# Finding codes in f16, a mix that reads PSUM, a pre-scaled receptance and one product for both weighted parts

## The chip, the cores and the metric

One Trainium2 chip, the same program on its 8 cores, each with its own part of the input. No core talks to another. The metric is the device time of the slowest core, in microseconds (us).

## The reference, cut to what matters

The input is x (4, 2048, 256). A layer norm is followed by a recurrent attention and a product-key feed-forward, and the result is `x + s * silu(ffn(xn))`:

```
xprev = pad(xn)[:, :T];  xx = xprev - xn
xxx = xn + xx * time_maa_x                      # the mix
...
k = k * exp(w * mk)
S = S * exp(w) + (S kk) b + v k ;  y = S r      # per token and head, a scan
bonus = (r * k * time_faaaa).sum(-1) * v        # per head of 16 channels
...
v1, i1 = top_k(s1, 10) ; v2, i2 = top_k(s2, 10) # 64 keys on each side, 8 heads
vals, best = top_k(v1 + v2, 10)                 # of the 10 x 10 pairs
expert = (i1 * 64 + i2)[best]                   # the code of each pick
h = gelu(x . W_down[expert]) * softmax(vals) ;  out = h . W_up[expert]
```

A code is i1 * 64 + i2 with 64 keys on each side, a whole number from 0 to 4095.

## The kernel before, in words

**Scan.** Each core runs 8 segments side by side. A round is 16 steps (j), a tile of the feed-forward is two rounds, 32 steps (jt 0 to 31), 128 tokens; there are 16 rounds and 8 tiles, so 256 steps. A step is a closed loop: VectorE multiplies the state by the key (`t_kk`, L1695), TensorE sums over the head (`ps_u`, two matmuls at L1735), VectorE multiplies by `behind` (L1701) and adds `t_dvk` (L1712) into the `ring`. GpSimd (POOL) makes `t_dvk` (L798, L804) from the ring's last state, and between that the products of the readout (L766, L773), the values times keys (L752) and small roots.

**What sets the order.** Every engine's instructions stand in an order that is written out by hand. On VectorE a step has three places for other work: `beside` (between L1695 and L1701, while TensorE multiplies), `between` (L1701 to L1712) and `after` (behind L1712). Tables at the top of the file (KEYS_AT, PAIRS_AT, CODES_AT, PAIR_UP_AT, DIFF_AT, EXPERTS_AT, TIMES_..._EARLY) say at which jt and in which place (0, 1, 2) each piece runs. Semaphores count finished pieces; the chain `cb` counts the links of the picks. Before step 0 there is a ramp, round -1, in which the picks of tile 0 and the projection of round 0 run with three slots jt to a j and no scan.

**What the change touches.**
- The picks of a tile run one tile ahead of its experts. `first_eight` (L1273), `strike_out` (L1278, L1280), `next_eight` (L1285) and `next_places` (L1290) find the best 16 of a row; for the keys by quarters of four rows, for the 27 candidate pairs of each of 8 heads in two quarters. The struck-out rows of the pairs lie in `cand2`, four rows that both quarters use in turn. `pair_up` (L1319) makes the pairs' sums (`cand`) and their codes (`candi`), in f32.
- `differences` (L1326, L1328) makes the differences for the softmax and the places as floats. `codes_match` (L1333) compares 10 places with 27 numbers for two heads at once (540 f32), `codes_pick` (L1338) multiplies by the codes, `codes_sum` (L1342) sums. That is four times each in a tile, at jt 22, 24, 25 and 26.
- The experts' weights: for each of 8 chunks of a tile ScalarE makes low one-hots `oh_e`, and VectorE multiplies them by the two halves of the weight, `times_first_part` (L1416) and `times_second_part` (L1419). The first runs in `beside` at jt 5, 16, 18, 21 and in `between` at 8, 12, 23, 31; the second in `after`, but at 21. TensorE's `weights` reads both.
- The mix: `a_shift` (L1168, L1170) at j 1 of each round. The bonus: `a_kfin` (L1234, L1238) at j 13 makes r * fa * k, two instructions with a scalar for each partition.

## Time and profile before

| what | value |
|---|---|
| median of 3 runs (range) | 1204.29 us (1203.36 to 1207.13) |
| the profiled execution's own time | 1201.96 us |
| its span, slowest core (all cores) | 1200.2 us (1192.3 to 1200.2) |
| busy: PE, PEld, DVE, ACT, POOL | 1026.7, 814.2, 1046.7, 750.7, 870.4 us |
| chain that ended last, by engine | DVE 42%, PE 28%, POOL 13%, issue 7%, ACT 6%, DMA 3% |
| DMA, mean over the span | 45 GB/s |

PE is TensorE's matmuls, PEld its weight loads, DVE is VectorE, ACT ScalarE, POOL GpSimd. The chain is followed back from the last instruction to what released each one. The span is between the first and the last instruction; the time of the execution also holds a little around it. PEclk is the clock that TensorE was granted, as a share of its upper level (2.4 GHz); the lower level, 1.2 GHz, is 0.5. The first steps of the scan start some 80 us into the span; the last 72 us are an end stage that the change does not touch.

### The profile page before, as it was taken

To read this page: it belongs to the slowest core of one execution; us is meant where nothing else is said; L and a number is where in the kernel's file an instruction comes from. 1 tells how busy PE (TensorE), PEld (TensorE's weight loads), DVE (VectorE), ACT (ScalarE), POOL (GpSimd) and SP (SyncE) were. 2 spreads that over 40 slices of the span, in tenths; PEclk is the share of its full clock that TensorE was granted. 3 is DMA by queue.
4 is the path that set the end of the run, shared out by engine and by line. 5 is a ranking of instruction groups with operands and counts; after the bars stand their busy time and mean duration, and the time that the engine had idled before them with its cause. 6 is when DMAs were issued, how large, how long until landed. Compare 5 with 4: busy or idle time off the path is not lost.

```text
span 1200.2 us, 22819 instructions; the slowest of 8 cores (1192.3 to 1200.2 us)
## 1 busy us (share of the span) xinstructions
PE 1026.7 (86%) x7326; PEld 814.2 (68%) x7326; DVE 1046.7 (87%) x3485; ACT 750.7 (63%) x1744; POOL 870.4 (73%) x1160
## 2 busy tenths in 40 slices
PE   3558899998999899998999899989999898987873
PEld 2436677786777677776778677767777676865752
DVE  3878799999999999999999999999999998576448
ACT  1355674876757775867577675777497667764111
POOL 0025779788987889787988888788978799778400
PEclk9666799999999999999999999999999999999976
DMA  9310101011010101010110101010101010012341
GB/s 306 115 41 1 36 21 46 26 29 35 17 48 9 45 20 46 25 43 21 39 33 16 49 12 47 15 42 22 42 25 43 22 34 25 17 37 55 119 123 35
DMA packets 80983, 53.53 MB, mean 45 GB/s; under 512 B 51808, under 2 KB 77536, under 8 KB 80224
## 3 DMA queue, kind: packets, MB, share of 16 engines
q1 hardware_dynamic: 80864, 52.08, 15.3%
q8 instruction: 58, 0.95, 0.3%
q14 instruction: 61, 0.50, 0.1%
HBM read 41.77 MB, written 10.29 MB: 43 GB/s over the span
## 4 chain that ended last, share of the span: by engine, by line
DVE 42%; PE 28%; POOL 13%; issue 7%; ACT 6%; DMA 3%; DVEq 0%; SPq 0%; POOLq 0%; ACTq 0%
PE ps_h L1735 10%; PE ps_a L1735 7%; PE ps_u L1735 7%; DVE ring L1712 5%; DVE t_kk L1695 5%; DVE ps_u L1701 4%; POOL t_dvk L798 3%; POOL t_dvk L804 3%; PE ps_f L1735 3%; POOL zr L773 3%; DVE topi L1290 2%; DVE scores L1278 2%; POOL zr L766 2%; DMA x_ff<-in_x 2%; DVE topi L1280 2%
## 5 line engine op out<-in xcount | busy, mean ns | idle before, releaser
L798 POOL TENSOR_TENSOR t_dvk<-ring,decay 128x384 f32<-128x384 f32 x256 | 234.3, 915 | 137.7 <-DVE ring L1712 137.5
L1735 PE MATMUL ps_u<-t_kk,cst 128*128 128x384 f32 x512 | 229.5, 531 | 73.9 <-DVE t_kk L1695 71.9
L1701 DVE TENSOR_TENSOR ps_u<-ps_u,behind 128x384 f32<-128x384 f32 x256 | 142.5, 557 | 67.4 <-PE ps_u L1735 67.0
L773 POOL TENSOR_TENSOR zr<-ring,r_t 128x256 f32<-128x256 f32 x252 | 191.2, 774 | 0.0
L1735 PE MATMUL ps_f<-zr,cst 128*128 128x192 f32 x1024 | 185.8, 329 | 2.2 <-DVE zr L1459 2.2
L804 POOL TENSOR_TENSOR t_dvk<-t_dvk,vk 128x128 f32<-128x128 f32 x256 | 169.3, 661 | 24.8 <-POOL t_dvk L798 0.9
L1735 PEld LDWEIGHTS ps_f<-zr,cst 128*128 128x128 f32 x1024 | 168.7, 190 | 16.9 <-issue 4.2
L1735 PEld LDWEIGHTS ps_u<-t_kk,cst 128*128 128x128 f32 x512 | 85.3, 194 | 125.3 <-DVE t_kk L1695 114.5
L905 ACT ACTIVATE oh_a<-iota_e,neg_hi 80x128 f16<-80x128 f16 x512 | 161.8, 387 | 0.0
L1712 DVE TENSOR_TENSOR ring<-ps_u,t_dvk 128x384 f32<-128x384 f32 x256 | 140.2, 547 | 5.0 <-issue 0.5
L1695 DVE TENSOR_TENSOR t_kk<-ring,ps_k 128x384 f32<-128x384 f32 x256 | 139.9, 547 | 4.1
L1735 PEld LDWEIGHTS ps_h<-xh,wdown 128*128 128x128 f32 x1024 | 130.6, 202 | 16.2 <-ACT gh L1057 5.2
L1735 PE MATMUL ps_h<-xh,wdown 128*128 128x128 f32 x1024 | 135.4, 289 | 0.9 <-ACT gh L1057 0.3
L1735 PE MATMUL ps_h<-wup,gh 128*128 128x256 f32 x512 | 128.0, 399 | 0.0
L1735 PEld LDWEIGHTS ps_h<-wup,gh 128*128 128x128 f32 x512 | 102.9, 203 | 24.1 <-issue 3.0
L766 POOL TENSOR_TENSOR zr<-ring,k_fin 128x64 f32<-128x64 f32 (+1 forms) x192 | 114.0, 609 | 0.0
L752 POOL TENSOR_TENSOR vk<-vk,k_fin 128x256 f32<-128x256 f32 x128 | 96.1, 765 | 1.1 <-DVE k_fin L1234 1.1
L910 ACT ACTIVATE oh_a<-oh_a 80x512 f16<-80x512 f16 x128 | 80.6, 630 | 4.1
L1735 PE MATMUL ps_a<-xf,cst 128*128 128x64 f32 (+2 forms) x576 | 73.1, 283 | 6.9 <-DVE xf L1193 5.0
L1735 PEld LDWEIGHTS ps_a<-xf,cst 128*128 128x128 f32 (+1 forms) x576 | 70.5, 196 | 12.0 <-DVE xf L1193 5.6
L1735 PEld LDWEIGHTS ps_s<-oh,oh_a 80*128 80x128 f16 x2048 | 66.1, 97 | 18.0 <-issue 11.7
L1057 ACT ACTIVATE gh<-ps_h 128x512 f32<-128x512 f32 x64 | 38.2, 597 | 48.5 <-PE ps_h L1735 47.6
(285 smaller groups left out, 2016.4 us busy)
## 6 DMA issues: line engine op xcount, KB each, us to landing
vk<-v_scratch SPq DMA_DIRECT2D x128, 128.0 KB
x_in<-in_x SPq DMA_DIRECT2D x16, 256.0 KB, 2.8
wdown<-in_down SPq DMA_DIRECT2D x1, 4096.0 KB, 24.5
wup<-in_up SPq DMA_DIRECT2D x1, 4096.0 KB, 37.5
wdown<-kept SPq DMA_DIRECT2D x3, 960.0 KB, 10.1
cst<-in_params SPq DMA_DIRECT2D x1, 2651.5 KB, 10.5
kept_v<-xxx SPq DMA_DIRECT2D x16, 128.0 KB, 1.9
kept<-yr SPq DMA_DIRECT2D x30, 64.0 KB, 2.0
```

The lines of the kernel that those rows point to most:

```text
L752: gp.tensor_tensor(o, o, v(k_fin[n % 2], m * TOK + q * QT + SS, (0, N), (1, SS)), ALU.mult).then_inc(s_vk, 1)
L766: i = gp.tensor_tensor(v(zr, base + 2 * ZK + i0, (STEPS, FIRST), (OT, N), (1, count)), states(STEPS * q + i0 - 1, m * HW + 2 * OWN * N, FI ...
L773: i = gp.tensor_tensor(v(zr, base + (kind - 1) * ZK, (STEPS, OWN), (OT, N), (1, STEPS)), states(STEPS * q, m * HW + (kind - 1) * OWN * N, ...
L798: gp.tensor_tensor(v(t_dvk, 0, *STATE), state_after(j - 1), of_step(decay[turn.par], j), ALU.mult).then_inc(s_pd, 1)
L804: gp.tensor_tensor(o, o, v(vk, j // STEPS * VQ + j % STEPS, (N * SS, HALVES), (STEPS, OWN), (SS, N)), ALU.add).then_inc(s_dvk, 1)
L905: i = sc.activation(v(oh_a[k % HIGH_BUFFERS], m * P, (1, P), n=SEL), v(iota_e16, 0, (2, P), n=SEL), ACT.Abs, bias=v(neg_hi, k * CH + m, (1 ...
L910: sc.activation(o, o, ACT.Relu, bias=1.0, scale=-1.0).then_inc(s_high, 1)
L1057: sc.activation(v(gh, q * 512, (1, 512)), ps_h[:, :], ACT.Gelu).then_inc(s_gelu, 1)
L1695: ve.tensor_tensor(v(t_kk, 0, *STATE), state_after(j - 1), of_step(before, j), ALU.mult).then_inc(s_tkk, 1)
L1701: ve.tensor_tensor(v(ps_u, 0, *STATE), v(ps_u, 0, *STATE), of_step(behind[par], j), ALU.mult).then_inc(s_ub, 1)
L1712: ve.tensor_tensor(state_after(j), v(ps_u, 0, *STATE), v(t_dvk, 0, *STATE), ALU.add).then_inc(s_state, 1)
L1735: return te.matmul(o, lhs, rhs, start=first, stop=last)
```

## The change

It has five parts.
1. Codes are found in f16. The code of a pair less 2048 is a whole number that f16 holds, so `codes16`, `match16`, `iota_c16` and `pos16` are f16; match, pick and sum take four heads at once (1080 elements), with the head innermost, and run twice in a tile instead of four times. The sum reads with a step of four elements (8 bytes). 2048 is added back where the sum is turned into an integer.
2. `cand2` has eight rows, so next_eight and next_places of the pairs can run later: at jt 19 and 22 instead of 12 and 14. The cast of the places is split in two (jt 22, 24), the differences move from jt 15 to 24, and with them the exponential on ScalarE from jt 16 to 25.
3. The mix reads its last operand from PSUM (`ps_a0`) instead of the copy in SBUF.
4. ScalarE makes r * fa (`r_fa`, two activations at j 10); at j 13 one VectorE product of 128 elements takes the place of two with scalars of 64.
5. `oh_1` and `oh_2` become one tile `oh_12` with the parts alternating by pairs of columns, and `times_both_parts` makes it with one product of 1024 f16. It runs in `beside` at jt 5, 8, 16, 18, 21 and in `after` at 12, 23, 31.

```diff
-DVE_LINKS = (2, 2, 4, 121)
+DVE_LINKS = (2, 2, 4, 116)
...
-            "next_eight": ((12, 0), (14, 1)), "next_places": ((12, 2), (14, 2))}
-CODES_AT = {"match": ((22, 0), (24, 0), (25, 0), (26, 0)), "pick": ((22, 0), (24, 0), (25, 1), (26, 0)),
-            "sum": ((22, 1), (24, 1), (25, 2), (26, 1))}
+            "next_eight": ((19, 0), (22, 1)), "next_places": ((22, 0), (22, 2))}
+PLACES_AT = ((22, 1), (24, 0))
+CODES_AT = {"match": ((24, 0), (25, 1)), "pick": ((24, 0), (26, 0)), "sum": ((25, 0), (26, 0))}
...
-DIFF_AT = 15
+DIFF_AT = 24
...
-TIMES_FIRST_EARLY, TIMES_SECOND_EARLY = (5, 16, 18, 21), (21,)
+TIMES_EARLY = (5, 8, 16, 18, 21)
...
+        r_fa = sb("r_fa", OW2)
...
+        w12_t = sb("w12_t", 2 * P, F16, SEL)
+        w1_t, w2_t = [v(w12_t, 2 * part, (4, P // 2), (1, 2), n=SEL) for part in range(2)]
+        oh_12 = [sb(f"oh_12{i}", 2 * CH * ER, F16, SEL) for i in range(2)]
...
                     if turn.project and j == 10:
+                        need(act, s_rkf, n)
+                        for m in range(HALVES):
+                            i = sc.activation(v(r_fa, m * OT, (1, OT)), v(r_t[nxt], m * OT, (1, OT)), ACT.Copy,
+                                              scale=c_("fa", m, (1, 1)))
+                        i.then_inc(s_rfa, 1)
                         act.wait_ge(s_kkraw, n + 1)
...
                     i = ve.scalar_tensor_tensor(v(xxx, m * TOK, (1, TOK)), v(xx, m * TOK, (1, TOK)),
-                                                c_("maax", m, (1, 1)), v(xnt, m * TOK, (1, TOK)),
+                                                c_("maax", m, (1, 1)), v(ps_a0, m * TOK, (1, TOK)),
                                                 ALU.mult, ALU.add)
...
-                for m in range(HALVES):
-                    i = ve.scalar_tensor_tensor(v(rkf, m * OT, *PACKED), v(r_t[p], m * OT, *PACKED),
-                                                c_("fa", m, (1, 1)), own(k_fin[p], m), ALU.mult, ALU.mult)
+                dve.wait_ge(s_rfa, n + 1)
+                i = ve.tensor_tensor(v(rkf, 0, (OT, HALVES), *PACKED), v(r_fa, 0, (OT, HALVES), *PACKED),
+                                     v(k_fin[p], FIRST * STEPS, (TOK, HALVES), *OWN_DIMS), ALU.mult)
...
-            def pair_up(dst, src, runs):
+            def pair_up(o, src, runs, head, place):
                 for i0, ni, nj, at in runs:
-                    i = ve.tensor_tensor(v(dst, at, (NCAND, FH), (nj, ni), (1, nj)),
+                    i = ve.tensor_tensor(v(o, at * place, (head, FH), (nj * place, ni), (place, nj)),
...
+            def places_as_halves(q):
+                cb.wait()
+                cb.inc(ve.tensor_copy(v(pos16, 4 * q, (1, 4), (FH, TOPK)), v(pos, 64 * q, (16, 4), (1, TOPK))))
+            grid = v(match16, 0, (4 * NCAND, TOPK), (4, NCAND), (1, 4))
+            def codes_match(q):
+                cb.wait()
+                cb.inc(ve.tensor_tensor(grid, v(pos16, 4 * q, (FH, TOPK), (0, NCAND), (1, 4)),
+                                        v(iota_c16, 0, (0, TOPK), (4, NCAND), (1, 4)), ALU.is_equal))
+            def codes_pick(q):
+                cb.wait()
+                cb.inc(ve.tensor_tensor(grid, grid, v(codes16, 4 * q, (0, TOPK), (FH, NCAND), (1, 4)), ALU.mult))
+            def codes_sum(q):
+                cb.wait()
+                cb.inc(ve.tensor_reduce(v(sel, 4 * q * TOPK, (TOPK, 4), (1, TOPK)),
+                                        v(match16, 0, (1, 4), (4 * NCAND, TOPK), (4, NCAND)), AX, ALU.add))
...
+            def times_both_parts(n, k):
                 dve.wait_ge(s_low, NCH * n + k + 1)
+                ve.tensor_tensor(v(oh_12[k % 2], 0, (4 * ER, CH // 2), (2 * ER, 2), (2, ER), (1, 2), n=SEL),
+                                 v(oh_e[k % 2], 0, (2 * ER, CH // 2), (0, 2), (2, ER), (1, 2), n=SEL),
+                                 v(w12_t, 2 * k * CH, (4, CH // 2), (2, 2), (0, ER), (1, 2), n=SEL),
                                  ALU.mult).then_inc(s_oh, 1)
...
-    nc = _bacc.Bacc("TRN2", target_bir_lowering=False, num_devices=CORES, dynamic_dma_scratch_size=8192)
+    nc = _bacc.Bacc("TRN2", target_bir_lowering=False, num_devices=CORES, dynamic_dma_scratch_size=4096)
```

The rest follows from these: one setup copy for `iota_c16`, the weights' two parts written into `w12_t` with the same instructions as before, and TensorE's `weights` reading `oh_12` with other offsets.

## Rows read from the trace of the kernel before

**Rows 1.** The page, busy time by engine: us, share of the span, instructions.
```profile
PE 1026.7 (86%) x7326; PEld 814.2 (68%) x7326; DVE 1046.7 (87%) x3485; ACT 750.7 (63%) x1744; POOL 870.4 (73%) x1160
```

**Rows 2.** Waits, whole run: who waited for whom, us in total, times, longest.
```profile
DVE ps_u L1701 <- PE ps_u L1735: 67.0, 66, 3.7
...
ACT xxx L1015 <- POOL kk L817: 36.1, 7, 5.3
...
DVE xf L1184 <- PE ps_a L1735: 12.4, 9, 6.6
```

**Rows 3.** Timeline of a step at jt 22: start, length (us), engine, line, output<-inputs.
```profile
704.08 0.55 DVE L1695 TENSOR_TENSOR t_kk<-ring,ps_k 128x384 f32<-128x384 f32 x1
...
704.55 1.16 DVE L1333 TENSOR_TENSOR scores<-posf,cst 128x540 f32<-128x540 f32 x1
...
704.69 0.91 PE L1735 MATMUL ps_u<-t_kk,cst 128*128 128x384 f32 x2
...
705.09 1.34 POOL L798 TENSOR_TENSOR t_dvk<-ring,decay 128x384 f32<-128x384 f32 x1
...
705.74 1.27 DVE L1338 TENSOR_TENSOR scores<-scores,pairs 128x540 f32<-128x540 f32 x1
```

**Rows 4.** Windows, one tile: jt 0-4, 5-11, 12-16, 17-21, 22-26, 27-31; busy us, PEclk.
```profile
353.50:375.60 22.10, 19.92 (x159) 16.79 (x160) 21.70 (x118) 19.93 (x51) 15.25 (x21) 1.00 0.09 28
375.70:403.40 27.70, 25.97 (x192) 21.42 (x190) 26.31 (x110) 20.65 (x50) 23.72 (x33) 1.00 0.17 42
403.40:424.20 20.80, 17.54 (x149) 13.02 (x150) 20.58 (x81) 13.58 (x21) 17.15 (x24) 1.00 0.08 23
424.30:442.60 18.30, 17.15 (x159) 13.47 (x158) 17.37 (x39) 14.41 (x30) 15.21 (x21) 1.00 0.05 16
442.70:464.60 21.90, 20.13 (x150) 15.93 (x149) 21.32 (x32) 12.04 (x36) 20.47 (x25) 0.92 0.20 46
464.70:483.40 18.70, 18.51 (x93) 14.53 (x91) 17.76 (x48) 11.10 (x32) 17.50 (x25) 1.00 0.09 29
```
The columns are the stretch, its length, then busy us (instructions) of PE, PEld, DVE, ACT and POOL, PEclk, the DMA share and GB/s.

**Rows 5.** VectorE's groups, each form apart: xcount | busy us, mean ns | idle before.
```profile
L1419 DVE TENSOR_TENSOR oh<-oh_e,w_t 80x512 f16<-80x512 f16 x64 | 35.9, 560 | 0.0
L1416 DVE TENSOR_TENSOR oh<-oh_e,w_t 80x512 f16<-80x512 f16 x64 | 34.0, 532 | 1.3 <-ACT oh_e L926 1.3
L1338 DVE TENSOR_TENSOR scores<-scores,pairs 128x540 f32<-128x540 f32 x32 | 31.5, 985 | 0.9
L1333 DVE TENSOR_TENSOR scores<-posf,cst 128x540 f32<-128x540 f32 x32 | 30.1, 939 | 0.1
L1186 DVE SCALAR_TENSOR_TENSOR xf<-ps_a,cst,xx 128x128 f32<-128x128 f32 x96 | 28.0, 341 | 0.0
...
L1342 DVE TENSOR_REDUCE sel<-scores 128x20 f32<-128x540 f32 x32 | 22.4, 700 | 0.1
L1170 DVE SCALAR_TENSOR_TENSOR xxx<-xx,cst,xnt 128x128 f32<-128x128 f32 x32 | 20.1, 667 | 0.6
...
L1238 DVE SCALAR_TENSOR_TENSOR xxx<-r_t,cst,k_fin 128x64 f32<-128x64 f32 x32 | 15.0, 508 | 0.6
...
L1290 DVE FIND_INDEX8 pos<-vals,pairs 128x8 uint32<-128x27 f32 x64 | 10.3, 177 | 0.0
...
L1285 DVE MAX8 vals<-pairs 128x8 f32<-128x27 f32 x64 | 7.0, 170 | 0.0
...
L1478 DVE TENSOR_REDUCE r_t<-scores 128x128 f32<-128x1024 f32 x1 | 1.9, 1859 | 0.0
```

**Rows 6.** One line's durations: ns, least/median/most, over the run.
```profile
L1416 DVE TENSOR_TENSOR oh<-oh_e,w_t x64: 405/473/1011, 78.2 to 1096.8; 80x512 f16<-80x512 f16 x64
```

**Rows 7.** Windows, the first 32 steps and the last 27, columns as in rows 4.
```profile
83.70:220.00 136.30, 117.94 (x817) 91.14 (x818) 117.90 (x398) 89.40 (x207) 101.74 (x134) 0.86 0.09 25
...
1008.00:1128.00 120.00, 108.27 (x801) 87.22 (x801) 76.95 (x148) 64.57 (x139) 96.93 (x139) 0.97 0.19 54
```

**Rows 8.** The chain that ended last, in the ramp: start, us, what.
```profile
60.20 0.73 DVE scores L1333
```

More of the change, by code:

```diff
@@ L72 @@
 WSCALE = 8192.0
+CODE_MID = 2048.0
 NEG = -3.0e38
@@ L293, in build @@
         hi_f = Part(scores, 256, FH * 16)
-        eqp = Part(scores, 384, 2 * TOPK * NCAND)
-        pairs = sb("pairs", (2 * FH + 4) * NCAND)
+        pairs = sb("pairs", 4 * P)
         q_t = Part(pairs, 0, 4 * P)
         cand = Part(pairs, 0, FH * NCAND)
-        candi = Part(pairs, FH * NCAND, FH * NCAND)
-        cand2 = Part(pairs, 2 * FH * NCAND, 4 * NCAND)
+        codes16 = sb("codes16", NCAND * FH, F16)
+        match16 = sb("match16", TOPK * NCAND * 4, F16)
+        iota_c16 = sb("iota_c16", NCAND * 4, F16)
+        cand2 = Part(pairs, FH * NCAND, FH * NCAND)
         vals = sb("vals", FH * 16)
         pos = sb("pos", FH * 16, U32)
-        posf = sb("posf", FH * 16)
+        pos16 = sb("pos16", TOPK * FH, F16)
         sel = sb("sel", SEL)
@@ L320, in build @@
         oh_e = [sb(f"oh_e{i}", CH * ER, F16, SEL) for i in range(2)]
-        oh_1 = [sb(f"oh_1{i}", CH * ER, F16, SEL) for i in range(2)]
-        oh_2 = [sb(f"oh_2{i}", CH * ER, F16, SEL) for i in range(2)]
+        oh_12 = [sb(f"oh_12{i}", 2 * CH * ER, F16, SEL) for i in range(2)]
         gh = sb("gh", ER * P)
@@ L395, in build @@
         s_kfin = sem("s_kfin")
+        s_rfa = sem("s_rfa")
         s_rkf = sem("s_rkf")
@@ L1125, in _ @@
             ve.tensor_copy(ident16[:, :], c_("ident", 0, (1, P)))
+            ve.tensor_copy(v(iota_c16, 0, (4, NCAND), (1, 4)), c_("iota_c", 0, (1, NCAND), (0, 4)))
             ve.tensor_tensor(v(change16, 4, (1, P - 4)), c_("ident", 4, (1, P - 4)), c_("ident", 0, (1, P - 4)), ALU.subtract)
@@ L1315, in second_keys, with pair_up_at @@
                                         v(hi_f, 0, (16, FH), (1, 16)), ALU.add))
-            def pair_up(dst, src, runs):
+            def pair_up(o, src, runs, head, place):
                 for i0, ni, nj, at in runs:
-                    i = ve.tensor_tensor(v(dst, at, (NCAND, FH), (nj, ni), (1, nj)),
+                    i = ve.tensor_tensor(v(o, at * place, (head, FH), (nj * place, ni), (place, nj)),
                                          v(src, i0, (32, FH), (1, ni), (0, nj)),
                                          v(src, 16, (32, FH), (0, ni), (1, nj)), ALU.add)
-                return i
+                cb.inc(i)
+            def pair_up_at(jt):
+                for codes, runs in PAIR_UP_AT.get(jt, ()):
+                    if codes:
+                        cb.wait()
+                        pair_up(codes16, topif, [RUNS[i] for i in runs], 1, FH)
+                    else:
+                        pair_up(cand, topv, [RUNS[i] for i in runs], NCAND, 1)
             def differences():
@@ L1383, in picks_at @@
                     best_at(PAIRS_AT, pair_rows, jt, place)
+                    for q, at in enumerate(PLACES_AT):
+                        if at == (jt, place):
+                            places_as_halves(q)
                     codes_at(jt, place)
@@ L1587, in beside @@
                 if turn.pick:
-                    for codes, runs in PAIR_UP_AT.get(jt, ()):
-                        if codes:
-                            cb.wait()
-                        cb.inc(pair_up(*((candi, topif) if codes else (cand, topv)), [RUNS[i] for i in runs]))
+                    pair_up_at(jt)
                     if jt == DIFF_AT:
@@ L1602, in beside @@
                         one_hots(u, k)
-                    if jt in TIMES_FIRST_EARLY:
-                        times_first_part(u, k)
-                    if jt in TIMES_SECOND_EARLY:
-                        times_second_part(k)
+                    if jt in TIMES_EARLY:
+                        times_both_parts(u, k)
                 stats_at(turn, j, jt, once, 0)
@@ L1647, in between @@
                         pick_second_parts()
-                for u, k in one_hots_at(turn, jt):
-                    if jt not in TIMES_FIRST_EARLY:
-                        times_first_part(u, k)
             def after(turn, j, jt, once):
@@ L1668, in after @@
                     weigh(turn.t - 1, NCH - 1)
-                for _, k in one_hots_at(turn, jt):
-                    if jt not in TIMES_SECOND_EARLY:
-                        times_second_part(k)
+                for u, k in one_hots_at(turn, jt):
+                    if jt not in TIMES_EARLY:
+                        times_both_parts(u, k)
             for stage in range(3):
@@ L1955, in weights @@
                         lhs = v(oh_a[k % HIGH_BUFFERS], (m // 2) * 2 * P + m % 2, (2, P), n=SEL)
-                    at = (m // 2) * 2 * ER + m % 2
+                    at = (m // 2) * 4 * ER + m % 2
                     more = min(2, (CH - m + 1) // 2)
                     mm(v(ps_s[k % 2], m * ER, (2 * ER, more), (1, ER)), lhs,
-                       v(oh_1[k % 2], at, (2 * ER, more), (2, ER), n=SEL), True, False)
-                    i = mm(o, lhs, v(oh_2[k % 2], at, (2, ER), n=SEL), False, True)
+                       v(oh_12[k % 2], at, (4 * ER, more), (2, ER), n=SEL), True, False)
+                    i = mm(o, lhs, v(oh_12[k % 2], at + 2 * ER, (2, ER), n=SEL), False, True)
                 i.then_inc(s_s, 1)
```

35 lines of the change are left out of this document (10 added, 25 removed).

## The prediction, made before the change was run

> **What bounds the kernel now.** I read the busy times first. VectorE is busy 87% of the span and TensorE 86% [rows 1], so the question is which of the two ends last in each step. The waits say it: VectorE waits for TensorE's `ps_u` in only 66 of 256 steps, 67 us in all [rows 2]. A step's timeline shows the common case: at jt 22 TensorE has finished `ps_u` at 705.60 (704.69 + 0.91), but VectorE's own work in `beside` lasts until 707.01 (705.74 + 1.27) [rows 3]. The windows of one tile give the room behind that: of 129.5 us VectorE works 125, TensorE 119.2, POOL 109.3, and TensorE is idle 2.2, 1.7, 3.3, 1.15, 1.8 and 0.2 us in the six stretches [rows 4]. So VectorE sets the pace, TensorE is close behind it, and between jt 27 and 31 both are full. Time taken from VectorE arrives, up to what TensorE has left.
>
> Two prices are read from the same rows. A VectorE product with both inputs in SBUF takes longer while POOL works: L1333 takes 0.73 us in the ramp [rows 8], 939 ns in the mean [rows 5] and 1.16 us at jt 22, beside a POOL product that itself takes 1.34 us [rows 3]. The form with one input in PSUM (L1186, 128 elements) takes 341 ns, the one with both in SBUF (L1170, 128 elements) 667 [rows 5]. And neighbours overlap: L1333 begins at 704.55, 0.08 us before `t_kk` ends [rows 3], so an instruction costs its duration less 0.08 unless it waits for the one ahead.
>
> **The change, part by part (VectorE).**
>
> *Match and pick.* 64 instructions of 0.96 us in the mean [rows 5]. In f16, 512 elements take 405 ns at best [rows 6], 540 f32 0.73 [rows 8]; if f16 goes at twice the pace, these two give 1.14 ns per f32 element, 0.57 per f16 element and 0.11 fixed. So 1080 f16 elements cost what 540 f32 cost, and there are half as many instructions: -31 us, or 3.85 a tile.
>
> *Sum.* It takes 700 ns for 540 elements [rows 5]. With 0.11 fixed, 1080 take 1.29 at the same pace. The only other reduce, L1478, steps over 64 bytes and takes 1859 ns for 1024 elements [rows 5]; at its pace 1080 take 1.96. The step here is 8 bytes, next to the 4 of L1342, so I take 1.29: 16 of them for 32 of 0.70, -1.8 us, 0.2 a tile. At the other end it is +9. The Trainium skill (SBUF — State Buffer, Door 1: The DMA port swizzle) says that SBUF is read in lines of 16 bytes and runs at full rate while a line gets at least two hits; by that rule the 8-byte step pays nothing and the sum stays at 1.29, by L1478's row it would be 1.96.
>
> *Low one-hots times both parts.* Two instructions of 532 and 560 ns [rows 5] cost 0.93 together; one with 512 f16 elements more costs 0.546 + 0.29 - 0.08 = 0.76. -0.17 for each of 64 chunks, -11 us, 1.4 a tile.
>
> *Mix.* Four instructions a tile of 667 ns become the form of L1186, 341 ns [rows 5]: -10.4 us, 1.3 a tile. If the order of the inputs mattered, nothing would be gained; that is the other end.
>
> *Bonus.* Two of 508 ns [rows 5], 0.86 with the overlap, become one product of 128 elements, between 341 (L1186) and 667 (L1170); I take the middle, 0.42 after overlap. -0.44 a round, -7 us, 0.9 a tile. Two ScalarE activations are added at j 10, ahead of the square of kk. In 7 of 16 rounds ScalarE waits there for POOL's `kk`, 36.1 us in all [rows 2], which covers them; in the other nine, 0.5 us each, 4.5 us at most, taken at nothing because TensorE's norm stands behind a step's other matmuls. The new waits: VectorE's for `s_rfa` at j 13 has only `rkf` and the step's L1701 queued behind it and is met three steps earlier; ScalarE's for `s_rkf` is met a round earlier.
>
> *Small things.* One cast more for a tile, about the 0.18 us of the small instructions of [rows 5]: +1 us in all. The setup copy for `iota_c16` lies ahead of the long weight loads: nothing. The moved exponential stands behind ScalarE's tanh of the same round, before the same wait for `kk` [rows 2]: nothing, or a function-table load of ScalarE that this wait covers. The codes' pair-up keeps its instructions; its writes now step over 16 bytes, which at L1478's pace [rows 5] is 216 elements a tile x 0.7 ns, 0.15 us, and I take nothing. No DMA is issued, moved or passed, on SP or elsewhere, and the smaller DMA scratch only frees space; POOL issues no DMA here.
>
> Sum: 7.5 us of VectorE a tile, 60 of its 1046.7.
>
> **Where it falls.** next_eight and next_places cost 7.0/16 + 10.3/16 = 1.1 us a quarter [rows 5]; two quarters leave jt 12 to 14, with 0.3 of differences from 15, and come back as 0.44 at jt 19 and 1.7 + 0.3 at 22 to 24. By stretches VectorE changes by -0.65 (jt 0-4: half the mix), -0.35 (5-11: two chunks), -3.3 (12-16: the moved 2.5, a bonus, two chunks), -0.55 (17-21: mix and two chunks less 0.44), -2.05 (22-26: -3.85 -0.2, +2.0 moved, +0.15 cast, a chunk) and -0.6 (27-31: a bonus, a chunk). Against TensorE's idle time [rows 4] I let arrive: 0.65; 0.3; 2.6 (jt 16 is already at TensorE's pace: both products now stand in `beside`, where one stood); 0.9, since the 0.44 at jt 19 lies in a wait for `ps_a` of 12.4/9 us [rows 2]; 1.2, since POOL has 1.4 us left there and VectorE's shorter steps run into it; and 0 in the last, where a TensorE that is 0.2 us from full takes back some 0.25 of the stretch before. 5.4 us a tile; what is late next is TensorE's `ps_u`, behind the other matmuls of the step before.
>
> Six tiles give 32.4. The first 32 steps, at a granted clock of 0.86 [rows 7], are TensorE's in part: 4.0. In the last 27 steps VectorE works 77 of 120 us [rows 7] and only a few hold it: 1.0. In the ramp the chain runs through match, pick and sum [rows 8]; four sets of 0.73 + 0.73 + 0.70 become two of 0.73 + 0.73 + 1.29, -3.1, and I take 2.5 because TensorE's queries and ScalarE's one-hots are on the chain soon after. Together 39.9 us: the profiled execution's 1201.96 (its span 1200.2 and 1.8 around it) becomes 1162. It stood 2.3 below the median, so the median becomes **1164**.
>
> **Rivals.**
>
> *All of it arrives.* If TensorE's idle time can be used in full, 7.5 a tile: 3 + 6 + 45 + 1.5 = 55 us, 1149. For it: 10.3 us a tile of TensorE idle [rows 4]. Against: the last two stretches have 2.0 of it where 2.65 is saved.
>
> *TensorE swallows most.* If the shorter steps at jt 12 to 16 only make `ps_u` wait behind the down products, 2.5 a tile arrive: 19 us, 1185. For it: 86% [rows 1] and the full stretch at jt 27. Against: TensorE idles 3.3 of 20.8 us just there [rows 4].
>
> *The f16 forms run at one element a cycle* (the change does not do what it says). 1024 elements then take 1.28 + 0.14 of waiting - 0.08 = 1.34 where 0.93 stood, +26 us; 1080 take 1.35 + 0.23 = 1.58 for two of 0.96, -11; with the rest -3 us in all: 1202, no change. Against: 405 ns for 512 [rows 6], with pairs as the innermost run, as here.
>
> *TensorE's clock falls* (slower). The first 32 steps had 0.86 and took 136.3 us [rows 7], a tile near 1.00 takes 130 [rows 4]: 2 x 0.14 x 136.3 = 38 us at the lower level, 1.2 GHz, cost 6.3, or 0.17 a us. Its place is jt 22 to 26, the one stretch of a tile with 0.92 [rows 4], after steps in which TensorE idles. It decides once some 255 us more are spent at the lower level, since (40 + 3.6) / 0.17 = 255; with 300 us it is 1164 + 51 = 1215. Against: the change takes idle time from TensorE, it adds none.
>
> **How the numbers follow.** What a measurement here can tell from no change is about 0.3%, 3.6 us. Forecast 0.62; all arrives 0.13; swallowed 0.14; one element a cycle 0.06; the clock 0.05. Faster by over 0.3%: the first three and a little of the fourth, 0.90; within: most of the fourth, 0.05; slower: 0.05. The range leaves out the last two rivals (0.11) and the far edges of the others. It reaches down past "all arrives" by 3 us, and up to 1188: "swallowed" and 3 us more, which also holds the forecast with the sum at L1478's pace (+11), the mix without gain (+7) and 4.5 for ScalarE.
>
> **What would show it.** Right: L1333 and L1338's successors 16 times each at 0.9 to 1.0 us, the sum near 1.3, the product of 1024 near 0.84, the mix near 0.34, VectorE's busy time down by 55 to 65 us, its waits for `ps_u` up from 67 us to over 100, a tile of 124 to 125 us. Wrong: a product of 1024 above 1.3 us (f16 not at twice the pace), a sum near 2.0 (the step), VectorE's idle time for `ps_u` up by as much as its work falls (TensorE swallows it), PEclk below 0.9 in the middle slices, or new waits of VectorE for POOL's `t_dvk` at jt 22 to 24 beyond 0.5 us a tile.

## The result and the profile after

The changed kernel takes 1189.2 us (median of 4 runs beside 1204.5 of the kernel before, 4 runs). The ratio is 0.9864, 95% interval 0.9837 to 0.9890: 15 us faster. The forecast was 40 us faster, 1164 with a range of 1146 to 1188. The sign is right, the size is not. The profiled execution took 1188.2 us, its span is 1186.4. Times here and below are medians of all runs, while ratios and intervals leave out the runs in a slower state of the chip, in which the cores of one die show a lower granted clock (one of these four, 1216.1 us).

The page of the kernel after, busy times as in [rows 1]:

```profile
PE 1030.5 (87%) x7326; PEld 821.0 (69%) x7326; DVE 1012.0 (85%) x3366; ACT 759.1 (64%) x1776; POOL 864.2 (73%) x1160
```

VectorE lost 34.7 us of busy time (1046.7 less 1012.0) where 60 were forecast. Its groups by form, kernel after (columns as in [rows 5]):

```profile
L1440 DVE TENSOR_TENSOR oh<-oh_e,w_t 80x1024 f16<-80x1024 f16 x64 | 50.8, 794 | 1.0 <-ACT oh_e L929 1.0
L1362 DVE TENSOR_REDUCE sel<-match 128x40 f32<-128x1080 f16 x16 | 20.4, 1274 | 0.3
L1358 DVE TENSOR_TENSOR match<-match,codes 128x1080 f16<-128x1080 f16 x16 | 15.5, 971 | 0.3
L1353 DVE TENSOR_TENSOR match<-pos,iota_c 128x1080 f16<-128x1080 f16 x16 | 13.6, 847 | 0.3
L1179 DVE SCALAR_TENSOR_TENSOR xxx<-xx,cst,ps_a 128x128 f32<-128x128 f32 x32 | 9.7, 345 | 0.6
L1247 DVE TENSOR_TENSOR xxx<-r_fa,k_fin 128x128 f32<-128x128 f32 x16 | 7.7, 482 | 0.5
...
L1348 DVE CAST pos<-pos 128x40 f16<-128x40 uint32 x16 | 7.1, 444 | 0.3
L1328 DVE TENSOR_TENSOR codes<-scores 128x80 f16<-128x80 f32 x8 | 6.6, 821 | 0.3
L1328 DVE TENSOR_TENSOR codes<-scores 128x24 f16<-128x24 f32 x8 | 6.5, 810 | 0.0
L1328 DVE TENSOR_TENSOR codes<-scores 128x40 f16<-128x40 f32 x16 | 6.2, 388 | 0.0
...
L1343 DVE TENSOR_TENSOR dif<-vals 128x80 f32<-128x80 f32 x8 | 5.0, 630 | 0.3
```

The big instructions cost what was forecast, to about a tenth: match and pick 0.85 and 0.97 us (forecast 0.96), the sum 1.27 (1.29), the product of 1024 0.79 (0.84), the mix 0.345 (0.341). The small ones did not. The same work in the kernel before, same view:

```profile
L1319 DVE TENSOR_TENSOR pairs<-scores 128x24 f32<-128x24 f32 x8 | 5.7, 709 | 0.0
L1319 DVE TENSOR_TENSOR pairs<-scores 128x80 f32<-128x80 f32 x8 | 4.3, 538 | 0.3
...
L1319 DVE TENSOR_TENSOR pairs<-scores 128x40 f32<-128x40 f32 x16 | 3.6, 224 | 0.0
...
L1326 DVE TENSOR_TENSOR dif<-vals 128x80 f32<-128x80 f32 x8 | 1.9, 234 | 0.0
L1328 DVE CAST posf<-pos 128x128 f32<-128x128 uint32 x8 | 1.8, 219 | 0.0
```

The three forms of the pair-up rise from 13.6 to 19.3 us, the differences from 1.9 to 5.0, the casts from 1.8 to 7.1: 14 us in these rows alone, of the 25 that are missing. Another 4.3 us are in an instruction that the change doesn't touch (below, at the one product).

Waits of the kernel after (who waited for whom: us in total, times, longest), to be read beside [rows 2]:

```profile
DVE ps_u L1716 <- PE ps_u L1750: 79.9, 82, 3.7
...
PE ps_a L1750 <- ACT oh_e L926: 15.5, 16, 2.3
```

VectorE's waits for TensorE rose by 13 us only, but the last line matters: TensorE itself waits for ScalarE's one-hots. It did so before the change too, as the same line of the kernel before shows:

```profile
PE ps_a L1735 <- ACT oh_e L923: 15.0, 16, 2.3
```

Windows of the kernel after, jt 12 to 16 of the tile of [rows 4], third row there (20.80 us, VectorE 20.58, PEclk 1.00):

```profile
397.10:418.80 21.70, 19.04 (x150) 14.57 (x151) 18.08 (x53) 13.10 (x19) 17.14 (x24) 0.92 0.07 23
```

VectorE has 2.5 us less to do there (3.3 were forecast), and the stretch is 0.9 us longer, at a lower granted clock. By stretches, as a mean over 8 cores and tiles 1 to 6, taken from the starts of `t_kk` in the trace (us; in brackets what the prediction let arrive); below that the change of VectorE's busy time in the same stretches, with its forecast:

```
              jt 0-4  5-11    12-16   17-21   22-26   27-31   tile
before        22.20   27.73   21.13   18.37   22.24   18.98   130.64
after         21.72   27.57   21.22   17.25   22.11   19.35   129.22
difference    -0.48   -0.16   +0.09   -1.12   -0.13   +0.37   -1.42
(forecast     -0.65   -0.3    -2.6    -0.9    -1.2    +0.25   -5.4)
VectorE busy  -0.56   +0.63   -2.64   -0.95   -0.32   -0.46   -4.30
(forecast     -0.65   -0.35   -3.3    -0.55   -2.05   -0.6    -7.5)
```

Six tiles lack 24 us of the forecast, nearly all in two stretches: jt 12 to 16 and 22 to 26. They failed in different ways: at jt 12 to 16 VectorE's work went and the time stayed, at 22 to 26 the work itself hardly went (0.32 of 2.05). The ramp gave 2.3 us (mean over the cores; forecast 2.5).

TensorE's timeline tells why nothing arrived at jt 12 to 16 (start, length, what, in brackets the idle time before it and what ended it). First the kernel before, in the same tile:

```profile
404.03 0.91 PE L1735 MATMUL ps_u<-t_kk,cst 128*128 128x384 f32 x2 [1.40 <-DVE t_kk L1695]
405.55 0.38 PE L1735 MATMUL ps_a<-ident,hif 128*80 128x512 f16 x1 [0.61 <-ACT oh_e L923]
...
405.99 1.95 PE L1735 MATMUL ps_h<-xh,wdown 128*128 128x128 f32 x16
...
408.64 0.91 PE L1735 MATMUL ps_u<-t_kk,cst 128*128 128x384 f32 x2 [0.37 <-DVE t_kk L1695]
...
413.57 0.38 PE L1735 MATMUL ps_a<-ident,hif 128*80 128x512 f16 x1 [0.98 <-ACT oh_e L923]
...
421.90 0.91 PE L1735 MATMUL ps_u<-t_kk,cst 128*128 128x384 f32 x2 [0.64 <-DVE t_kk L1695]
```

and the kernel after:

```profile
397.67 0.91 PE L1750 MATMUL ps_u<-t_kk,cst 128*128 128x384 f32 x2 [1.31 <-DVE t_kk L1710]
399.29 0.59 PE L1750 MATMUL ps_a<-ident,hif 128*80 128x512 f16 x1 [0.70 <-ACT oh_e L926]
...
400.10 3.21 PE L1750 MATMUL ps_h<-xh,wdown 128*128 128x128 f32 x16
...
403.47 0.81 PE L1750 MATMUL ps_u<-t_kk,cst 128*128 128x384 f32 x2
```

Of the 3.3 us that TensorE idled in this stretch before the change, only 0.37 and 0.64 ended with VectorE's `t_kk` inside it. 0.61 and 0.98 were waits for ScalarE's one-hots, and the other 0.6 is the end of the 1.40 us before jt 12, where nothing got shorter (1.31 after). After the change `ps_u` of jt 13 stands right behind the down products, and these, the same 16, take 3.21 us instead of 1.95: the clock records have the lower level from 399.32 to 402.73. Why ScalarE is late is in its timeline, kernel after:

```profile
394.21 1.28 ACT L1054 ACT_TABLE_LOAD   x1
395.50 0.51 ACT L1054 ACTIVATE decay<-xf,mhalf_b 128x256 f32<-128x256 f32 x1
...
396.63 1.28 ACT L1065 ACT_TABLE_LOAD   x1
397.92 0.60 ACT L1065 ACTIVATE gh<-ps_h 128x512 f32<-128x512 f32 x1
398.42 0.72 ACT L926 ACTIVATE oh_e<-ps_a 80x512 f16<-80x512 f32 x1
```

Two loads of function tables, 1.28 us each, around the exponentials of the decay, stand ahead of the one-hots, as they do in the kernel before. This agrees with the Trainium skill (ScalarE activation tables: per-element evaluation and per-set limits, What a function is on this engine), by which functions in different sets are one load of 1283 ns apart.

### The profile page after: what moved, and what is told of

It reads as the page before. It is cut to its first block, busy times and chain, and to the rows that moved or that the text cites. A ratio compares the mean times of both kernels' runs of the same rounds, so it can differ in the third digit from the quotient of the medians.

```text
span 1186.4 us, 22748 instructions; the slowest of 8 cores (1181.6 to 1186.4 us)
## 1 busy us (share of the span) xinstructions
PE 1030.5 (87%) x7326; PEld 821.0 (69%) x7326; DVE 1012.0 (85%) x3366; ACT 759.1 (64%) x1776; POOL 864.2 (73%) x1160
## 4 chain that ended last, share of the span: by engine, by line
PE 36%; DVE 26%; POOL 16%; ACT 14%; issue 6%; DMA 1%; DVEq 0%; SPq 0%; POOLq 0%; ACTq 0%
PE ps_a L1750 10%; PE ps_h L1750 9%; PE ps_f L1750 7%; PE ps_u L1750 6%; POOL t_dvk L801 4%; POOL t_dvk L807 4%; POOL zr L776 4%; DVE ring L1727 3%; PE ps_s L1750 3%; DVE t_kk L1710 3%; DVE ps_u L1716 2%; POOL zr L769 2%; ACT L1065 2%; ACT gh L1065 2%; DVE scores L1287 1%
## 5 line engine op out<-in xcount | busy, mean ns | idle before, releaser
L801 POOL TENSOR_TENSOR t_dvk<-ring,decay 128x384 f32<-128x384 f32 x256 | 231.8, 905 | 133.6 <-DVE ring L1727 133.6
L807 POOL TENSOR_TENSOR t_dvk<-t_dvk,vk 128x128 f32<-128x128 f32 x256 | 174.9, 683 | 24.8 <-POOL t_dvk L801 0.9
L1750 PEld LDWEIGHTS ps_h<-xh,wdown 128*128 128x128 f32 x1024 | 135.2, 208 | 16.4 <-ACT gh L1065 4.9
L1750 PE MATMUL ps_h<-xh,wdown 128*128 128x128 f32 x1024 | 139.3, 294 | 0.8 <-ACT gh L1065 0.4
L769 POOL TENSOR_TENSOR zr<-ring,k_fin 128x64 f32<-128x64 f32 (+1 forms) x192 | 108.5, 581 | 0.0
```

The source lines that it names most:

```text
L769: i = gp.tensor_tensor(v(zr, base + 2 * ZK + i0, (STEPS, FIRST), (OT, N), (1, count)), states(STEPS * q + i0 - 1, m * HW + 2 * OWN * N, FI ...
L801: gp.tensor_tensor(v(t_dvk, 0, *STATE), state_after(j - 1), of_step(decay[turn.par], j), ALU.mult).then_inc(s_pd, 1)
L807: gp.tensor_tensor(o, o, v(vk, j // STEPS * VQ + j % STEPS, (N * SS, HALVES), (STEPS, OWN), (SS, N)), ALU.add).then_inc(s_dvk, 1)
L1750: return te.matmul(o, lhs, rhs, start=first, stop=last)
```

## The experiments

Each ratio is to the kernel before, run beside it, with its 95% interval. "Starts" counts how often the granted clock fell to the lower level, in the clock records of 8 cores and tiles 1 to 6 (48 tiles). Gains and losses by steps are means over the same 48 tiles, of one execution each.

**One part alone.** Four kernels, each the kernel before with the lines of one part of the diff: the mix (3), the bonus (4), the one product (5), the f16 codes with the moved picks (1 and 2).

> The kernel before with the mix reading PSUM alone. Theory A (what a step on VectorE loses arrives where VectorE sets the pace, and is lost only at jt 12 to 15, where TensorE waits for ScalarE): the two mixes of a tile stand at jt 1 and 17, where the changed kernel's steps were shorter by 0.55 and 0.90 us; 1.45 us x 8 tiles = 12 us at most, so 1194 (1192 to 1198). Theory B (TensorE takes back most of everything, wherever it is saved): a third of the 10 us of VectorE, 1201.

> The kernel before with the scaled receptance alone. Theory A: j 13 is jt 13 and 29; at 13 TensorE is waited for, at 29 TensorE is full, and ScalarE gets 0.5 us a round more, so next to nothing: 1203 (1200 to 1206). Theory B (the prediction's own term, 0.44 us a round, arrives): 1197.

> The kernel before with the one product for both weighted parts alone. Theory A: 0.3 us less of VectorE for each of 64 chunks; those at jt 5, 8, 18 and 21 arrived in the changed kernel with 0.32, 0.58, 0.16 and 0.24 us, those at jt 12 and 31 stand before TensorE's full steps: 1.3 us a tile, 1194 (1190 to 1198). Theory B (TensorE takes back most): a third of 19 us of VectorE, 1198 or above.

> The kernel before with the f16 codes and the moved picks alone (parts 1 and 2). Theory A: the three cheap parts give all of the 15 us, and this one, which the prediction held for the largest gain, gives nothing or costs: it empties jt 12 to 14, where TensorE waits for ScalarE's one-hots anyway, and fills jt 19 to 24, where VectorE sets the pace, with 2 us of moved work and small instructions that take 0.4 to 0.8 us instead of 0.2: 1206 (1200 to 1212). Theory B (the prediction's terms: match, pick and sum 3.65 us a tile less): 1183 or, with TensorE's share, 1193.

Measured: mix 1197.2 us, 0.9951 (0.9934 to 0.9968); bonus 1204.0, 1.0015 (1.0001 to 1.0029); one product 1207.4, 1.0028 (1.0017 to 1.0039); codes 1198.8, 0.9961 (0.9948 to 0.9974). The mix gains 6 us, inside A's range, at the steps that A named (jt 1 by 0.57, jt 17 by 0.91); the bonus is A's too: jt 13 gets shorter by 0.46, as forecast, and jt 14 gives 0.38 back, where VectorE waits longer for TensorE. The codes gain 5, outside A's range, which had nothing or a loss, and 6 us short of the nearer of B's values. The one product is slower; B's "1198 or above" has room for it, but neither theory gave a loss. Its steps show how: jt 5, 8, 18 and 21 get shorter by 0.33, 0.57, 0.16 and 0.23 us, and 9, 19 and 23 longer by 0.57, 0.16 and 0.65. Nearly all of the 0.57 at jt 9 is an instruction that nobody changed, the form of 32 in the pair-up of the pairs' sums; it comes earlier against POOL's products by what jt 8 saved. By form, first the kernel before, then the one product alone:

```profile
L1319 DVE TENSOR_TENSOR pairs<-topv 128x32 f32<-128x32 f32 x8 | 1.4, 180 | 0.0
...
L1318 DVE TENSOR_TENSOR pairs<-topv 128x32 f32<-128x32 f32 x8 | 5.7, 714 | 0.0
```

It takes 712 ns in the changed kernel too. At jt 22 and 23 VectorE, ahead of its time, waits for POOL; timeline of VectorE, kernel with this part alone:

```profile
449.90 0.56 DVE L1705 TENSOR_TENSOR ring<-ps_u,t_dvk 128x384 f32<-128x384 f32 x1 [0.34 <-POOL t_dvk L803]
...
454.56 0.56 DVE L1705 TENSOR_TENSOR ring<-ps_u,t_dvk 128x384 f32<-128x384 f32 x1 [0.89 <-POOL t_dvk L803]
```

The parts sum to 0.9955, the whole is 0.9864: they don't add.

**The moved picks put back.**

```diff
-            "next_eight": ((19, 0), (22, 1)), "next_places": ((22, 0), (22, 2))}
-PLACES_AT = ((22, 1), (24, 0))
+            "next_eight": ((12, 0), (14, 1)), "next_places": ((12, 2), (14, 2))}
+PLACES_AT = ((15, 0), (15, 1))
-DIFF_AT = 24
+DIFF_AT = 15
```

> The changed kernel with the moved picks put back: next_eight and next_places of the pairs at jt 12 and 14, differences and casts of the places at jt 15; the f16 codes stay. Theory A (TensorE is held by ScalarE at jt 12 to 15, so VectorE's time there was not on the path and what was taken out came back as waiting, while jt 22 to 24 pay in full): jt 12 to 15 stay within 0.3 us of 18.2 us, jt 22 to 26 get 1.0 to 1.8 us shorter, 1179 (1174 to 1184), faster than the changed kernel by 0.4 to 1.2%. Theory B (the prediction's placing: room at jt 12 to 16, none after 22): jt 12 to 15 get longer by 2.5 us, 1200 or more.

Measured: 1184.8, 0.9851 (0.9837 to 0.9864), not to be told from the changed kernel, so A's time is missed. The steps are near A's, jt 22 to 26 shorter by 1.6 us and jt 12 to 16 longer by only 0.4; but the ramp takes 80.4 us where it took 78.1. The f16 forms alone thus give the ramp nothing (80.5 before the change), though the prediction laid its gain to them; whether the moved picks alone would give it no run shows. VectorE's busy time shows what the moved work costs: 2.6 us a tile at jt 12 to 16 (18.04 to 20.61), but 3.5 at jt 22 to 26 (17.23 to 20.73), where the prediction had 2.0 and 0.15.

**Heads innermost in the codes' pair-up and the cast.** The order of the dimensions changes, nothing else; of the pair-up's write (its reads and the cast change likewise):

```diff
-v(o, at * place, (head, FH), (nj * place, ni), (place, nj))
+v(o, at * place, (nj * place, ni), (place, nj), (head, FH))
```

> The changed kernel; the codes' pair-up and the cast of the places run with the heads innermost, so they write 16 and 8 bytes in a row and read over 128 and 64. Theory A (the steps of 16 bytes in the writes make them dear): the pair-up of 80 falls from 0.82 to below 0.6 us and the cast from 0.44 to about 0.3. Theory B (they are dear because POOL works beside them, and a small number of elements pays a fixed part): both stay within 10%. In time: 1189 by B, 1186 by A, since jt 9 is TensorE's.

Measured: 1182.8, 0.9838 (0.9822 to 0.9853), an interval that still touches that of the changed kernel. Groups by form:

```profile
L1329 DVE TENSOR_TENSOR codes<-scores 128x24 f16<-128x24 f32 x8 | 5.6, 705 | 0.0
L1329 DVE TENSOR_TENSOR codes<-scores 128x40 f16<-128x40 f32 x16 | 5.1, 320 | 0.0
L1349 DVE CAST pos<-pos 128x40 f16<-128x40 uint32 x16 | 5.0, 312 | 0.3
...
L1329 DVE TENSOR_TENSOR codes<-scores 128x80 f16<-128x80 f32 x8 | 4.8, 599 | 0.3
```

The form of 80 falls from 821 to 599 ns, the cast from 444 to 312: A's numbers. By the Trainium skill (SBUF — State Buffer, Door 1: The DMA port swizzle) SBUF has lines of 16 bytes, and an access pays that goes to a new line each time. The old writes did so, and for them the trace agrees; the reads now go over 128 and 64 bytes, and whatever they pay is less than what the writes save. The sum's step of 8 bytes cost nothing (1.27 us), as the prediction had it from its rows, with the same page beside them.

**A relu in place of the gelu**, in the changed kernel and in the kernel before.

```diff
-ps_h[:, :], ACT.Gelu)
+ps_h[:, :], ACT.Relu)
```

> The changed kernel with a relu in place of the gelu (so the experts' part of the output is another), which leaves ScalarE without the two loads of function tables at jt 12. Theory A (TensorE at jt 12 and 13 waits for ScalarE's low and far one-hots, and these for the tables): its waits for oh_e and low_k at jt 12 and 13, 0.69 + 0.33 + 0.98 us a tile, fall below 0.5 together, VectorE's idle time at jt 13 and 14 falls from 3.2 us to below 2, 1179 (1172 to 1184). Theory B (TensorE is simply full there, or held by its clock alone): less than 0.3 us a tile, 1187 to 1190.

> The kernel before with a relu in place of the gelu (the experts' part of the output is another). The changed kernel became 15 us faster by this edit (1173.5), with 2.0 us of it at jt 13 and 14 of each tile. Theory A (the change opened room at jt 12 to 15 that ScalarE's table loads then held shut; before, VectorE set the pace there, so the loads cost little): less than half of that, 1198 (1195 to 1203), and jt 12 to 15 shorter by less than 0.7 us a tile. Theory B (the loads cost the same in either kernel, and what the change lost at jt 12 to 15 it lost for another reason): 15 us here too, 1188.

Measured: 1173.5, 0.9765 (0.9752 to 0.9779), for the changed kernel; 1196.4, 0.9935 (0.9922 to 0.9948), for the kernel before. The windows of jt 12 to 16 in the same tile, first the changed kernel with relu:

```profile
395.50:414.70 19.20, 17.41 (x149) 13.08 (x150) 17.95 (x52) 11.22 (x17) 17.13 (x23) 1.00 0.08 25
```

then the kernel before with relu:

```profile
404.80:425.60 20.80, 17.41 (x150) 13.14 (x151) 20.59 (x81) 11.73 (x19) 17.20 (x24) 1.00 0.07 22
```

In the kernel before this tile keeps its 20.80 us to the last digit of [rows 4], with VectorE full; in the changed one it falls from 21.70 to 19.20. In the mean over cores and tiles jt 12 to 16 lose 0.29 us before and 2.04 after the change. That is theory A in both: the change opened the room, and the table loads held it shut. The activation itself takes 597 ns either way; what goes is the loads, 39 of 73 in the run, and nearly all of the gain stands at jt 13 and 14. TensorE at jt 12, changed kernel with relu, has no wait left behind its `ps_u`, and its down products run at the upper level:

```profile
396.13 0.91 PE L1750 MATMUL ps_u<-t_kk,cst 128*128 128x384 f32 x2 [1.25 <-DVE t_kk L1710]
396.88 0.38 PE L1750 MATMUL ps_a<-ident,hif 128*80 128x512 f16 x1
...
397.32 1.95 PE L1750 MATMUL ps_h<-xh,wdown 128*128 128x128 f32 x16
```

**The low one-hots ahead of the gelu.** On ScalarE, at jt 11:

```diff
+                    if turn.jt + j == 11 and r >= 0:
+                        for u, k in low_at(turn, 11):
+                            low_one_hots(u, k)
...
-                        for u, k in low_at(turn, jt):
+                        for u, k in low_at(turn, jt) if jt != 11 else ():
```

> The changed kernel with one reordering on ScalarE: at jt 11 the low one-hots (two activations, no table of their own) go ahead of the gelu and its table load. Theory A (TensorE's wait of 0.69 us at jt 12 and the step 13 behind it hang on the 1.88 us of table load and gelu that stand before the low one-hots): the wait at jt 12 falls below 0.2 us, jt 13 gets shorter by 0.5 to 1.5 us, 1181 (1177 to 1186). Theory B (the gelu itself, later by 1.3 us, holds the down products of jt 12 as long): within 0.3 us a tile, 1187 to 1191.

Measured: 1190.0, 0.9883 (0.9868 to 0.9897): theory B. TensorE's timeline there:

```profile
399.70 0.38 PE L1753 MATMUL ps_a<-ident,hif 128*80 128x512 f16 x1
...
401.12 2.05 PE L1753 MATMUL ps_h<-xh,wdown 128*128 128x128 f32 x16 [0.82 <-ACT gh L1068]
```

The wait for `oh_e` is gone and stands again, 0.82 us, before the down products, which need the gelu that now comes behind the load. This order does not help.

**Idle matmuls where TensorE stood still** (below the fill: products that nobody reads, issued while TensorE would wait for `t_kk`), in the changed kernel and, in two forms, in the kernel before.

```diff
+FILL = {12: 5, 25: 6}
...
+                        if turn.jt + j in FILL:
+                            need(pe, s_yr, r)
+                            for _ in range(FILL[turn.jt + j]):
+                                mm(v(ps_f, 0, (1, P)), c_("headones", 0, (1, P)), ident)
                         pe.wait_ge(s_tkk, J * r + j + 1)
```

> The changed kernel with 5 idle matmuls of TensorE (128 by 128, into columns of ps_f that are overwritten before they are read) ahead of the wait for t_kk at jt 12, and 6 at jt 25, where TensorE stood still for 1.3 to 2.0 us. Theory A (it is this stop that lets the granted clock fall to its lower level for 3.4 us in every tile): PEclk stays 1.00 at both places, jt 13 falls by 0.9 to 1.1 us and jt 26 by 0.3 to 0.5, 1179 (1176 to 1184). Theory B (the clock falls for what TensorE does, or after a time, whether it stops or not): the lower level comes at the same places, or at others as often, 1189 or some us more.

> The kernel before with idle matmuls ahead of the wait for t_kk: 5 at jt 12, 3 each at jt 24 and 25. In its records the clock falls at jt 12 in 11 and at jt 24 or 25 in 32 of 48 tiles (8 cores, tiles 1 to 6), in the changed kernel's in 34 and 48. Theory A (the change brought the stops of TensorE and exposed it, so the loss is the change's): the fill gains far less here than the 12 us of the changed kernel, 3 to 6, 1199 (1197 to 1202). Theory B (both paid the same): 12 us, 1192.

> The kernel before with idle matmuls ahead of the wait for t_kk: 5 at jt 12, 3 at jt 25. Theory A (before, VectorE set the pace at these steps, and the clock fell in 43 of 48 tiles where it fell 83 times after the change): 1 to 5 us gained, 1200 (1198 to 1203). Theory B (the kernel before paid for its clock what the changed kernel pays): 10 us or more, 1193.

Measured: changed kernel 1176.7, 0.9778 (0.9765 to 0.9791); kernel before 1217.2, 1.0111 (1.0095 to 1.0128), where the fill at jt 24 waited for a copy of that very step (jt 24 longer by 2.7 us, an experiment that says nothing of the clock); without it 1197.3, 0.9941 (0.9927 to 0.9955). The windows of jt 12 to 16, changed kernel with the fill:

```profile
394.40:414.40 20.00, 17.72 (x154) 13.25 (x153) 18.06 (x53) 13.03 (x19) 17.14 (x23) 1.00 0.08 26
```

PEclk is 1.00 and the stretch 1.7 us shorter, with the work of VectorE the same. Starts of the lower level: 43 in the kernel before, 83 in the changed one (35 of them at jt 12 and 13, 48 at 24 and 25), 15 in the changed one with the fill, 9 in the kernel before with it. So the clock falls where TensorE stops: theory A. At jt 12 it took two stops. With the fill none of the 48 tiles has a fall there, though the wait for the one-hots behind `ps_u` stays (0.64 us in this tile); with relu none has either, in both kernels, though the stop before `ps_u` stays (1.25 us in the timeline above). A was too low for the kernel before: the fill gains 7 us there (0.0059 x 1204), in the changed one 10 (0.9864 to 0.9778). By the steps it is 0.55 us a tile before and 2.10 after. What the change itself lost to the clock is so 3 us by the ratios, whose intervals leave room for nothing, and 1.55 us a tile by the steps.

**Two and three edits together.** The first joins the picks put back and the heads innermost, the next three the fill with relu, with the heads innermost (fill 5 at jt 12, 5 at 25), and with both the heads innermost and the picks put back (fill 3 at jt 12, 2 at 25).

> The changed kernel with both edits that gained by themselves: the picks back at jt 12, 14 and 15 (1184.8) and the heads innermost in the codes' pair-up (1182.8). Theory A (they act at different steps, 22 to 26 and 9 to 11): the two gains add, 1.1 and 1.2 us a tile: 1177 (1174 to 1180). Theory B (the second gain was a shift of where the clock falls, which the first edit does as well): no better than the better one, 1182 to 1185.

> The changed kernel with the fill (1176.7 by itself) and with relu for gelu (1173.5 by itself; another output of the experts). Theory A (the table loads hold TensorE at jt 12 and 13 for 1.3 to 2 us a tile, clock apart, and the fill still helps at jt 25): jt 12 to 15 another 0.9 us shorter than with the fill alone, 1167 (1163 to 1171). Theory B (the loads cost only by way of the clock): no better than the better of the two, 1172 to 1177.

> The changed kernel with the fill (5 matmuls at jt 12, 5 at 25) and the heads innermost in the codes' pair-up and the cast. Theory A (the pair-up's price is a loss of its own, at jt 10 and 24 on VectorE's path): 0.5 to 0.8 us a tile more, 1171 (1168 to 1174). Theory B (in x_inner only the places where the clock falls moved): 1175 to 1178.

> As x_wi, with the picks back at jt 12, 14 and 15, and a fill of 3 at jt 12 and 2 at 25, where TensorE's stops are shorter then. Theory A (jt 22 to 26 gain 1.6 us by it, and jt 12 to 15, clock or not, have 1.5 us of VectorE's waiting to take them): 1167 (1163 to 1172). Theory B (with the clock up, jt 12 to 15 go at VectorE's pace, so that the picks cost there what they gain later): 1171 to 1177, no better than x_wi.

Measured: 1183.8, 0.9830 (0.9811 to 0.9849), B; 1167.3, 0.9692 (0.9675 to 0.9709), A; 1172.2, 0.9738 (0.9722 to 0.9754), A; 1179.1, 0.9801 (0.9784 to 0.9818), beyond B's edge. With relu beside the fill jt 12 to 16 go from 20.08 to 19.18 us, so the loads cost 0.9 us a tile beyond the clock; relu alone gives the same 19.18, so there the fall of the clock hangs on the loads as well. With the heads innermost jt 22 to 26 go from 21.63 to 20.84, a loss of its own, and jt 11 gets shorter by 0.4; 0.6 of that is given back at jt 12 to 21, so that a tile gains 0.5. And with the clock up the moved picks stand right: put back, with the smaller fill, they lengthen jt 12 to 16 by 1.1 us, 27 to 31 by 1.0 and the ramp by 1.5, and shorten 22 to 26 by 1.2. The fill with the heads innermost is the fastest kernel here that computes the reference: 31 us less than before, 15 (by the ratios) to 17 (by the medians) less than the changed one.

**One part undone, with the fill** (5 at jt 12; at 25 6 for the first, 3 for the second).

> The changed kernel with the fill, the one product for both weighted parts undone (two products for each chunk, as before). Theory A (its work arrives at jt 5, 18 and 21, is taken back at 9 and 19, and alone it only lost by where the clock fell): 0.4 to 0.9 us a tile longer than with the fill alone, 1181 (1179 to 1185). Theory B (it is no gain at all, whatever the clock): 1173 to 1178.

> The changed kernel with the f16 codes and the moved picks undone (mix, bonus and one product stay) and with a fill of 5 at jt 12 and 3 at jt 25. Theory A (even with the clock up, ScalarE's tables hold jt 13 and 14 and the small instructions take back part: this part is worth 1.0 to 1.8 us a tile and 2.3 in the ramp): 1188 (1185 to 1194). Theory B (clock aside, the prediction's 2.6 at jt 12 to 16 and 1.2 at 22 to 26 arrive): 1204 or more.

Measured: without the one product 1179.1, 0.9775 (0.9755 to 0.9796), which can't be told from 0.9778 with it, though the median lies at A's edge (by the steps a tile is 0.2 us shorter without it); without the codes and the moved picks 1194.9, 0.9921 (0.9906 to 0.9935), beyond A's edge by 1 us and far from B. Beside the other parts and the fill the codes and the moved picks are worth 17 us (0.0143 x 1204), more than three times what they gain alone; the one product nothing that could be told. The 17 us are not theirs alone: without them the smaller fill leaves 24 falls instead of 15, with 3.3 us a tile at the lower level instead of 1.1, and the wait for POOL at jt 23 that the one product met alone is back (0.6 us a tile).

## Why the prediction was wrong

- **The bound.** VectorE set the pace before, as said, and jt 17 to 21 show it: 0.9 forecast, 1.12 measured. The prices of the f16 forms, the sum, the mix and the product of 1024 were right to about a tenth. What they add up to was not: 34.7 us of VectorE fell away, not 60.
- **The step that failed first** is "Against TensorE's idle time [rows 4] I let arrive: ... 2.6". TensorE's 3.3 us at jt 12 to 16 were read as room. The timeline splits them: 0.6 us of a wait before jt 12 that the change doesn't touch, 1.6 of waits for ScalarE's one-hots, the first of them behind two table loads, and 1.0 that ended with VectorE. None of the 2.6 arrived (+0.09). The rival "TensorE swallows most" named the place and came nearest in time (1185). Its condition, `ps_u` behind the down products, holds, but the down products wait for ScalarE and then run at the lower level. Mended one after the other, the stretch falls from 21.22 to 20.08 (fill) and 19.18 (relu too), where the kernel before gains 0.3 by either alone; of the 2.7 us missing there some 2.0 are shown, the rest is open, though VectorE's work there fell by 2.64 where 3.3 were forecast.
- **The step that failed at jt 22 to 26** is a size, "-3.85 -0.2, +2.0 moved, +0.15 cast". The moved work with its casts costs VectorE 3.5 us a tile there, not 2.15, and what went is 3.8 with the chunk, not 4.2, so that 0.32 of 2.05 us was freed and 1.2 could not arrive.
- **The clock.** "The change takes idle time from TensorE, it adds none" is wrong. TensorE now waits for VectorE before `ps_u` at jt 25, where the moved small work lengthens jt 24; TensorE's timeline at jt 25, kernel before:

```profile
456.66 0.91 PE L1735 MATMUL ps_u<-t_kk,cst 128*128 128x384 f32 x2 [0.85 <-DVE t_kk L1695]
```

and kernel after:

```profile
450.13 1.30 PE L1750 MATMUL ps_u<-t_kk,cst 128*128 128x384 f32 x2 [1.37 <-DVE t_kk L1710]
```

  At jt 12 the stop is as long as before (1.3 and 1.4 us), yet the clock falls there in 35 tiles of 48 instead of 11. In both kernels relu takes all of these falls away, so they hang on ScalarE's loads; why there are more of them after the change is not settled. The rival of the clock was rightly placed at jt 22 to 26 and missed jt 12, and it took its share without turning the sign.
- **The small things.** "The codes' pair-up ... I take nothing", "the 0.18 us of the small instructions" and work moved at its old price: 14 us of VectorE in the rows above. Two causes are shown. The writes' step is one. The other is the new place, with the least, median and most of a line over the run (ns), kernel after, the cast:

```profile
L1348 DVE CAST pos<-pos x16: 247/458/492, 59.9 to 963.1; 128x40 f16<-128x40 uint32 x16
```

the same with the picks put back, its writes unchanged:

```profile
L1348 DVE CAST pos<-pos x16: 240/246/703, 59.4 to 927.1; 128x40 f16<-128x40 uint32 x16
```

and the differences, kernel after:

```profile
L1343 DVE TENSOR_TENSOR dif<-vals x8: 296/676/682, 64.2 to 965.3; 128x80 f32<-128x80 f32 x8
```

  The cast's least, 247, is in the ramp. At jt 24 the differences take 676 ns; put back to jt 15 they take 352 in the mean. That it is POOL's company that makes the place dear is argued, from the times; timeline of the kernel after:

```profile
446.62 1.23 POOL L769 TENSOR_TENSOR zr<-ring,k_fin 128x256 f32<-128x256 f32 x1
...
447.27 0.68 DVE L1343 TENSOR_TENSOR dif<-vals 128x80 f32<-128x80 f32 x1
```

  The differences start inside POOL's product and end 0.1 us behind its end. Not every meeting costs: before the change, at jt 15, they took 234 ns, though a POOL product ran beside them. The Trainium skill (SBUF — State Buffer, Who interferes with whom) has a VectorE instruction with two SBUF inputs contend with a GpSimd instruction that reads SBUF, and one with at most one such input not, outside the modes that use both port pairs. The mix, now with one of its two in PSUM, takes 340 to 348 ns wherever it stands, and agrees. The cast has one input, and its place changed its time all the same (246 to 458); whether it runs in such a mode no run here shows.
- **One product**, 1.4 us a tile: the price was right (0.79), the time did not arrive. At jt 5 it arrived (0.33); the 0.57 of jt 8 went to the sums' pair-up of 32 at jt 9, and in the kernel with this part alone POOL took 0.65 at jt 23. **Bonus**, 0.9 a tile: its 0.46 at jt 13 came back as a wait for TensorE at jt 14, and it cost 1.8 us alone. **Mix**: arrived. **Ramp**: 2.3 for 2.5, a hit by luck: the f16 forms that were to bring it bring nothing there without the moved picks.
